# Differential attention: three-part bf16 scores through DRAM, against fp32 scores in 32-row tiles

**Trace summary.** One profiled execution on the slowest core, in us unless ns is written; L12 is line 12 of the kernel. 1 busy time (PEld: TensorE's weight loads), 2 busy tenths in 40 slices (PEclk: granted clock), 3 DMA queues, 4 the chain that ended last, 5 costly groups with the idle time before them and its releaser, 6 DMA issues. The chain is left out here.

```text
span 574.7 us, 5672 instructions; the slowest of 8 cores (563.9 to 574.7 us)
## 1 busy us (share of the span) xinstructions
PE 438.9 (76%) x1960; PEld 193.1 (34%) x1960; DVE 289.8 (50%) x541; ACT 214.1 (37%) x428; POOL 151.4 (26%) x166
## 2 busy tenths in 40 slices
PE   1498897933798785898897869358978877789885
PEld 1153352411333331343233424224534433234223
DVE  3435954724845673684667692431445434532340
ACT  2114313410254562664565454144322314242330
POOL 4191340400642312644542370330010010000000
PEclk9989999975877996997999895569667558797996
DMA  8920000391293166017600000000000000000001
GB/s 257 347 89 1 1 1 0 83 145 19 78 143 51 62 84 83 2 42 125 83 2 1 2 2 1 0 2 0 1 0 1 1 0 0 1 0 1 0 0 29
DMA packets 11773, 25.02 MB, mean 44 GB/s; under 512 B 3232, under 2 KB 9568, under 8 KB 11232
## 3 DMA queue, kind: packets, MB, share of 16 engines
q1 hardware_dynamic: 11504, 24.50, 20.8%
q10 hardware_dynamic: 240, 0.15, 0.1%
HBM read 19.38 MB, written 5.11 MB: 43 GB/s over the span
## 5 line engine op out<-in xcount | busy, mean ns | idle before, releaser
L1069 DVE TENSOR_REDUCE a_nmx<-a_s 128x2 f32<-128x768 f32 x96 | 89.8, 951 | 41.0 <-PE a_s L897 40.7
L1005 ACT ACTIVATE a_et<-a_st 128x384 f32<-128x384 f32 x192 | 84.3, 493 | 61.3 <-PE a_st L911 59.3
L1716 DVE TENSOR_TENSOR k_gw<-k_gl,k_w 128x768 f32<-128x768 f32 x32 | 30.5, 953 | 48.9 <-PE k_a L1472 38.5
L1661 ACT ACTIVATE k_gl<-k_l 128x768 f32<-128x768 f32 x36 | 29.1, 811 | 52.1 <-PE k_l L1578 52.1
L897 PE MATMUL a_s<-n_ke,n_qe 96*128 96x384 bf16 x96 | 27.6, 382 | 19.1 <-PEq L74 14.7
L1578 PE MATMUL k_l<-k_hTr,w 64*128 64x384 f32 x144 | 39.7, 611 | 1.6 <-ACT k_r1wTf L1616 1.6
L911 PE MATMUL a_st<-a_qe,a_ke 99*128 99x384 bf16 x96 | 28.9, 365 | 13.0 <-DMA a_qe<-a_nT 7.0
L911 PE MATMUL a_st<-n_qe,n_ke 99*128 99x384 bf16 x96 | 29.3, 366 | 5.2 <-ACT a_et L1005 4.0
L1472 PE MATMUL k_a<-k_gw,w 128*64 128x384 f32 x128 | 30.8, 566 | 0.0
L897 PE MATMUL a_s<-a_ke,a_qe 96*128 96x384 bf16 x96 | 25.5, 348 | 6.0 <-DMA a_ke<-n_scratch 3.4
L923 PE MATMUL a_av<-a_et,a_val 128*32 128x384 f32 x192 | 24.2, 585 | 0.5
(11 more groups left out here) (378 smaller groups left out, 799.9 us busy)
## 6 DMA issues: line engine op xcount, KB each, us to landing
n_scratch<-n_parts SPq DMA_DIRECT2D x16, 288.0 KB, 2.3
w<-pack_dram SPq DMA_DIRECT2D x1, 3920.0 KB, 31.3
n_qe<-n_scratch SPq DMA_DIRECT2D x12, 192.0 KB, 6.7
n_ke<-n_scratch SPq DMA_DIRECT2D x12, 192.0 KB, 11.0
a_qe<-n_scratch SPq DMA_DIRECT2D x12, 192.0 KB, 6.9
a_ke<-n_scratch SPq DMA_DIRECT2D x12, 192.0 KB, 13.4
x_r<-x_dram SPq DMA_DIRECT2D x1, 2048.0 KB, 10.9
t_x<-x_dram SPq DMA_DIRECT2D x1, 2048.0 KB, 19.6
```

Source lines behind the costliest of these rows:

```text
L1005: act.activation(ET[g % 2][:, 2 * a + m, j, :], st_ps[m][:, 0:L], ACT.Exp).then_inc(s["ex"], 1)
L1069: v.tensor_reduce(nmx[g % 4][:, ic, a, :], s_ps[t % 2][:, :, 0:L], AX_X, ALU.max, negate=True).then_inc(s["mx"], 1)
L1661: act.activation(gl[tile % 3][:, :, :], l_ps[at % 2][:, :, 0:L], ACT.Gelu).then_inc(s["l_used"], 1)
L1716: v.tensor_tensor(gw[e % 2][:, :, :], gl[(NE * n + e) % 3][:, :, :], w_ps[:, 0:L].unsqueeze(1).broadcast_to([128, 2, L]), ALU.mult).then_i ...
```

**Timings so far.**

| | before |
|---|---|
| median of 3 runs | 577.93 us (574.23 to 578.24) |
| the profiled execution | 576.56 us, span 574.7 us on the slowest core |
| PE busy | 438.9 us (76%), 1960 instructions |
| DVE busy | 289.8 us (50%), 541 |
| ACT busy | 214.1 us (37%), 428 |
| POOL busy | 151.4 us (26%), 166 |
| mean granted TensorE clock of that core | 0.829 of full speed |

**Task.**

```python
q = x @ Wq;  k, v = split(x @ Wkv)          # 16 half heads of 16 channels; v: 8 heads of 32
q = q * 16 ** -0.5
attn = softmax(q @ k.T)                     # 384 x 384 for each of 16 half heads
attn = attn[:, :, 0] - lam * attn[:, :, 1]  # two half heads make one head
out = layer_norm(attn @ v) * (1 - LAMBDA_INIT) * sigmoid(x @ Wg + bg)
x = out @ Wout + bout                       # the residual is added here in the kernel
# then: experts, gate loop, experts again
```

**Change tried.** Queries and keys stay fp32 in SBUF. The projection's weights are padded so that each half head's 16 channels (and for the keys a row of ones) start at a multiple of 32 partitions: four half heads, a group, in one tile of 128 partitions, so eight projections an image in place of four. A score product works on 32 of the 128 rows of the array. The negated maxima are written by VectorE into row 16 of each 32 of a tile of zeros, transposed in fp32, and added to the queries by VectorE as they leave PSUM. All DMA of the stage goes, and GpSimd's splitting. The shifted scores of a unit are issued ahead of the scores for the maxima, in the other two of the four row tiles; AHEAD is 8. The tasks are placed anew.

```diff
-    by_channel = lambda m: m.reshape(64, 2, 8, DH).transpose(0, 1, 3, 2)
-    put("aqk", by_channel(w["L0_attn_Wq"]))
-    put("aqk", by_channel(w["L0_attn_Wkv"][:, :INNER]), 0, INNER)
+    padded = np.zeros((65, QK, 2, 4, ROW), f32)
+    by_row = lambda m: m.reshape(64, QK, 4, DH)
+    padded[0:64, :, 0, :, 0:DH] = by_row(w["L0_attn_Wq"])
+    padded[0:64, :, 1, :, 0:DH] = by_row(w["L0_attn_Wkv"][:, :INNER])
+    padded[64, :, 1, :, DH] = 1
+    put("aqk", padded)
...
-                sp.wait_ge(s["e_qe"], 192)
-
...
-    AHEAD = 14
+    AHEAD = 8
...
+        def frame(n):
+
+            tasks = {4: ("nt", GROUPS * n + 1), 10: ("nt", GROUPS * n + 2), 16: ("nt", GROUPS * n + 3),
+                     9: ("ot", GROUPS * n), 15: ("ot", GROUPS * n + 1), 21: ("ot", GROUPS * n + 2)}
+            if n + 1 < B:
+                tasks |= {22: ("nt", GROUPS * n + 4), 2: ("ht", n + 1), 17: ("vg", n + 1, 0), 18: ("vg", n + 1, 1), 19: ("vg", n + 1, 2)}
+                tasks |= {u: ("qk", n + 1, c) for c, u in enumerate((5, 6, 7, 8, 11, 12, 13, 14))}
...
-        PRIMING = {2: ("ht", 1), 4: ("qk", 1, 0), 6: ("qk", 1, 1), 8: ("nt", 0), 10: ("qk", 1, 2), 12: ("qk", 1, 3)}
+        PRIMING = {7: ("nt", 0)}
...
+        def unit_of_shifted(t):
+
+            return t // U, t // ROWS, (t % ROWS) // 2, 1 - t % 2
...
                 def scores(t):
                     n, g, ic, a = unit_of_scores(t)
-                    hd = 2 * (g % GROUPS) + a
-                    if t % U == 0 and n >= 1:
-                        pe.wait_ge(s["qe"], 192 * n)
+                    c = g % GROUPS
+                    if t % ROWS == 0 and n >= 1:
+                        pe.wait_ge(s["qk"], 2 * QK * (n - 1) + 2 * c + 2)
                     if t >= 2:
                         pe.wait_ge(s["mx"], t - 1)
                     for m in range(2):
-                        mm = pe.matmul(s_ps[t % 2][:, m, 0:L], qe[n % 2][0:96, 2 * hd + m, 128 * ic:128 * ic + 128], ke[n % 2][0:96, 2 * hd + m, :],
+                        rows = slice(ROW * (2 * a + m), ROW * (2 * a + m) + ROW)
+                        mm = pe.matmul(s_ps[t % 2][:, m, 0:L], qT[n % 2][rows, c, 128 * ic:128 * ic + 128], kT[n % 2][rows, c, :],
                                        start=True, stop=True)
                     mm.then_inc(s["s_ps"], 1)
 
                 def shifted_scores(t):
-                    n, g, j, a = unit_of_scores(t)
-                    hd = 2 * (g % GROUPS) + a
+                    n, g, j, a = unit_of_shifted(t)
+                    c = g % GROUPS
                     if t % ROWS == 0:
-                        pe.wait_ge(s["nx"], 16 * g + 16)
-                    if t == U:
-                        pe.wait_ge(s["ones1"], 1)
+                        pe.wait_ge(s["qs"], g + 1)
                     for m in range(2):
                         if t >= 1:
                             pe.wait_ge(s["ex"], 2 * t + m - 1)
-                        pe.matmul(st_ps[m][:, 0:L], ke[n % 2][:, 2 * hd + m, 128 * j:128 * j + 128], qe[n % 2][:, 2 * hd + m, :],
+                        rows = slice(ROW * (2 * a + m), ROW * (2 * a + m) + ROW)
+                        pe.matmul(st_ps[m][:, 0:L], kT[n % 2][rows, c, 128 * j:128 * j + 128], qS[g % 2][rows, :],
                                   start=True, stop=True).then_inc(s["st"], 1)
...
                     if name == "nt":
-                        pe.wait_ge(s["nlo"], m + 1)
-                        if m == 0:
-                            pe.wait_ge(s["ident"], 1)
+                        pe.wait_ge(s["mx"], ROWS * m + ROWS)
+                        pe.wait_ge(s["pad"], 2)
                         for j in range(NT):
-                            mm = pe.matmul(misc[0:12, 128 * j:128 * j + 128], np_[m % 2][:, j].rearrange("p a b -> p (a b)"), identb[:, :],
-                                           start=True, stop=True)
+                            mm = pe.transpose(misc[:, 128 * j:128 * j + 128], nmx[m % 2][:, j].rearrange("p a b -> p (a b)"), W("ident"))
                         mm.then_inc(s["nt_ps"], 1)
...
                 for t in range(LAST + 1):
+                    if t < END:
+                        shifted_scores(t)
                     if t + AHEAD < END:
                         scores(t + AHEAD)
-                    if t < END:
-                        shifted_scores(t)
                     if t >= 3 and t % 2 and (t - 3) // ROWS < ALL_GROUPS:
                         outputs((t - 3) // ROWS, (t - 3) % ROWS // 2)
...
-                        act.mul(parts[:, c, 0, :], misc[:, 0:L], DH ** -0.5 if c < 2 else 1.0).then_inc(s["hi"], 1)
+                        act.mul((kT if c % 2 else qT)[m % 2][:, c // 2, :], misc[:, 0:L], 1.0 if c % 2 else DH ** -0.5).then_inc(s["qk"], 1)
...
+                    if name == "nt":
+                        v.wait_ge(s["nt_ps"], m + 1)
+                        if m >= 2:
+                            v.wait_ge(s["st"], 2 * ROWS * (m - 1))
+                        v.tensor_tensor(qS[m % 2][:, :], misc[:, 0:L], qT[m // GROUPS % 2][:, m % GROUPS, :], ALU.add).then_inc(s["qs"], 1)
```

More of the change, by code:

```diff
@@ L86, in _ @@
             sp.wait_ge(stored, 16)
-Q_PARTS, K_PARTS = (0, 0, 0, 1, 1, 2), (0, 1, 2, 0, 1, 0)
-KR = 96 + 3
+QK, ROW = HEADS // 2, 32
 def front_buffers(nc, ctx):
@@ L100, in front_buffers @@
     front["hn"], front["hT"] = sb("hn", [128, NT + 1, C]), sb("hT", [128, L])
[L101 to L104, removed]
+    front["qT"], front["kT"] = (sb(n, [128, QK, L]) for n in ("qT", "kT"))
     front["val"], front["th"] = (sb(n, [128, NT, INNER]) for n in ("val", "th"))
-    front["scratch"] = nc.dram_tensor("n_scratch", (3, 2, 2, 128, L), BF16, kind="Internal").ap()
     return front
[L110 to L123, removed]
 def tok_stage(nc, mem, x, pack, txt):
@@ L172, in tok_stage @@
             ex z rz rzx p1 p2 v_ps vs b_ps b_used agg agb o_ps po o_done
-            fold_ps fold e_ones0 e_vsum e_vneg e_vcent e_vw e_pad e_one e_sm e_nm e_hc e_hs e_ssq e_ve e_rs e_hn e_ps e_ht e_hi e_rest e_mid e_lo e_val e_q_dram e_k_dram e_qe""")
-        FRONT = [("ht", 0)] + [("qk", c) for c in range(4)] + [("vg", c) for c in range(NT)]
+            fold_ps fold e_vsum e_vneg e_vcent e_vw e_pad e_one e_sm e_nm e_hc e_hs e_ssq e_ve e_rs e_hn e_ps e_used""")
+        FRONT = [("ht", 0)] + [("qk", c) for c in range(2 * QK)] + [("vg", c) for c in range(NT)]
+        FRONT_AT = [(0,), (1,), (2, 3), (4,), (5, 6), (7,), (8, 9), (10, 11)]
         front_ps = [(ahead_ps, stats_ps, misc)[j % 3] for j in range(len(FRONT))]
@@ L210, in _ @@
                 sp.wait_ge(s["txt"], 16)
[L211 to L216, removed]
-                sp.wait_ge(s["e_qe"], 192)
             @block.gpsimd
             def _(pl):
-                pl.memset(front["zero"][:, :], 0.0)
                 pl.memset(front["hn"][:, NT, :], 0.0)
@@ L234, in attention_front @@
                     pl.tensor_tensor(front["rs"][:, :], front["ve"][:, :], half[:, 0:NT], ALU.pow).then_inc(s["e_rs"], 1)
[L235 to L241, removed]
                 def patch_means(m, k, i):
@@ L319, in attention_front @@
                     hT, bank = front["hT"], front_ps[j]
+                    if j >= 1:
+                        pe.wait_ge(s["e_used"], max(j - 2, 1))
                     if name == "ht":
@@ L351, in output @@
                     if n == PAIRS - 1:
-                        pe.wait_ge(s["e_val"], NT)
+                        pe.wait_ge(s["e_used"], len(FRONT))
                     pe.wait_ge(s["rp"], n + 1)
@@ L414, in body @@
                         if last:
-                            attention_front(c)
+                            for j in FRONT_AT[c]:
+                                attention_front(j)
                     if not last:
@@ L457, in attention_front @@
                     if name == "ht":
-                        act.copy(front["hT"][0:64, :], bank[0:64, 0:L]).then_inc(s["e_ht"], 1)
+                        act.copy(front["hT"][0:64, :], bank[0:64, 0:L]).then_inc(s["e_used"], 1)
                     if name == "qk":
-                        act.mul(front["parts"][:, c, 0, :], bank[:, 0:L], DH ** -0.5 if c < 2 else 1.0).then_inc(s["e_hi"], 1)
+                        act.mul(front["kT" if c % 2 else "qT"][:, c // 2, :], bank[:, 0:L], 1.0 if c % 2 else DH ** -0.5).then_inc(s["e_used"], 1)
                     if name == "vg":
                         act.copy(front["val"][:, c, :], bank[:, 0:INNER])
-                        act.activation(front["th"][:, c, :], bank[:, INNER:2 * INNER], ACT.Tanh, scale=0.5).then_inc(s["e_val"], 1)
+                        act.activation(front["th"][:, c, :], bank[:, INNER:2 * INNER], ACT.Tanh, scale=0.5).then_inc(s["e_used"], 1)
                 def prologue():
@@ L659, in body @@
                             ahead(n + 1, 1 - k, c)
-                        if 1 <= c <= 4 and last:
-                            attention_rest(c - 1)
                     v.wait_ge(s["agg"], CH * n + CH + 2)
```

(157 more changed lines are left out.)

35 lines of the change are left out of this document (4 added, 31 removed), and 10 rows, old and new, of the table FRAMES.

**Effect.** Change in run time: +0.5%.

The changed kernel takes 579.24 us (median of 20 runs, 576.12 to 581.16) against 577.08 us for the kernel before on the same chips (20 runs); the ratio is 1.005, with a 95% interval of 1.0027 to 1.0074. The prediction was 543 us.

The account below looks back on a forecast made before the run. TensorE's work per unit was taken to set the loop's time. 577.9 - 14 (gap) + 3 (projections) - 7 (priming) - 22 (loop) = 538, plus 5 for waits: 543 us, 8 in 10 between 522 and 574.

Parts of the forecast that it names:

- the wait for the scratch transfers between the stages would go: Between token stage and first score product: the gap of about 14 us goes, less 3 us for four more projections.
- priming, the maxima made ahead of the loop, would fall from 19.4 to 12 us: Before the loop: 8 units of maxima in place of 14, without split or transposed DMA, 7 us less.
- four fp32 products would share the array in four row tiles: In the loop: two shifted products and two for the maxima overlap, 0.65 to 1.15 us a unit.
- The strongest way to the other side: 32-row tiles don't share the array: 3.5 us a unit, loop 338, kernel about 696 us; slower by over 1%: 0.11.
- a unit would cost 1.85 to 1.9 us and the loop 180: Loop of 96 units: scores, half an output group (0.32) and tasks (about 0.6) on TensorE; loop 22 us shorter.
- the highest cost that the forecast allowed: Upper end of the loop's cost a unit, 1.6 to 2.05 us.
- the likeliest sum: In the loop: scores, half an output group and tasks together likeliest cost 1.85 to 1.9 us a unit.
- the clock would stay as now: In the loop: unit price assumes the present clock; a lower granted clock at 2.4 us a unit would end near 590.

**Why the prediction was wrong.**

The main cause: the change frees TensorE of its waits for DMA and GpSimd, and TensorE spends what it frees on fp32 score products. With the same row tiles, order and tasks but queries, keys and shift in bf16 the kernel took 538.25 us; with them in fp32 it takes 579.24 us, against 577.08 us before. So everything else in the change is worth about 39 us, and the fp32 products cost 41. The forecast of 543 us was missed mainly in the loop, from the first exponential to the last (96 units, 24 an image; a unit is two score products for the maxima and two shifted ones, with their share of the rest): 180 us were forecast and 209.5 measured on the median core, 199.6 before. About 20 of those 29.5 us are the price of a unit at full clock, about 10 are the last image, which took 57.5 us.

- **That the wait for the scratch transfers between the stages would go: right, too large.** 14 us less 3 us of extra projections were forecast. The 14 us were read on the slowest core, where the gap shrank from 13.8 to 1.3 us; on the other seven it had been only 8.8 to 12.8. The token stage ends 2 us later, and on the median core the first score product comes 7.8 us sooner, not 11.
- **That priming, the maxima made ahead of the loop, would fall from 19.4 to 12 us: too large.** It takes 15.4 us. Eight units of maxima are done after 11.6 us, at 136.3 us; the first shifted query is added only at 139.52 us, because VectorE does the next image's norm and some constants ahead of it, and TensorE waits 4 us. On the median core the first exponential follows the first score product only 1.6 us sooner than before. The forecast counted the maxima and left VectorE's queue out.
- **That four fp32 products would share the array in four row tiles: right.** The strongest way to the other side was that they don't. They take 0.86 us together; when the shifted pair was put into the same two row tiles as the other pair, the pairs took 0.75 and 0.74 us one after the other, the median core's loop rose by 50 us and the kernel took 654.41 us. The Trainium skill, "TensorEngine Tiling (Array Packing)", Key Properties, says that tiles operate independently; the trace agrees, with those 0.86 against 1.49 us.
- **That a unit would cost 1.85 to 1.9 us and the loop 180: wrong, and the step that failed.** It costs 2.08 us at full clock, just above the highest cost that the forecast allowed, 2.05, and the loop grew by 9.9 us on the median core where 22 less was forecast. Start to start, in a queue that alternates between 32-row tiles, column tiles and the whole array, the four score products take 0.86 to 1.17 us, the value products 0.78, a projection of 384 columns 0.84, one of 512 columns 1.05. With 11 transposes of 0.48, 8 projections of 0.84, 3 of 1.05 and an output product of about 1.5 the tasks come to 0.69 us a unit, where 0.6 was forecast; half a value product comes to 0.39, priced at 0.32, half of the 0.65 us of streaming; and the scores to about 1.0, inside their forecast range of 0.65 to 1.15 but above the 0.93 to 0.98 that the likeliest sum used. That is 0.2 us a unit, 20 us in 96. For the projection 0.65 us was a true price in the old queue: between score products over the whole rows of the array it held TensorE for 0.65 to 0.71 us. In the changed queue the same projection takes 0.84, also when the score products beside it are bf16, so the 32-row tiles that make four score products cheap make a projection beside them dearer, by 0.13 to 0.19 us. The Trainium skill, "TensorEngine Tiling (Array Packing)", Key Properties, also says that changing the tiling mode drains the array; the trace agrees in that the projection's time grows with the changes beside it, 0.65 to 0.71 us with none, 0.75 with one, 0.84 with two, but it doesn't part a drain from a weight load that comes later.
- **That the clock would stay as now: not so in the middle, and in the change's favour.** The granted clock was 0.90 before from 206 to 306 us and 1.00 after from 190 to 290 us, with TensorE busy 41 of 50 us before and 48.5 after. In the last image it was 0.80 in both kernels, and there the new work is dear: 57.5 us on the median core against 47.7 before, with TensorE busy 50.2 of 58.4 us on the slowest core against 36.9 of 48.2. The whole growth of the loop lies in that image; the three ahead of it take 151.9 us together, 153.0 before. The forecast had one price for all 96 units and none for a last image at a lower clock.
- **What was left out.** The tail of attention grew by 4.4 us because two tasks of the third image were placed ahead of the last value products. And in the last image the last shift stood behind 4.3 us of routing arithmetic on VectorE: TensorE stood for 2.7 us. With that arithmetic one unit later the loop was 5.4 us shorter on the median core, but the kernel, 577.41 us, can't be told apart from the change: its two slowest cores began attention 3 us late and lost the rest in later stages that neither edit touches. The half clock at the end of attention doesn't hang on that wait alone: from 336 to 352 us two cores were granted 0.50 and 0.53 with the wait, and 0.50 both without it. Without the wait the last image still took 51.9 us against the 47.7 of the kernel before; the rest of its growth stays open, since no run parts the fp32 products at half clock from the placing of the tasks.
- **The order of issue** was not priced and is worth little: with the scores for the maxima first again the kernel took 581.2 us, an interval that overlaps, with the same loop on the median core. How far the maxima run ahead (8 units for 14) and where the tasks stand was changed too, and no run parts these from the rest.

So the sum comes to, on the median core: -7.8 at the boundary, -1.6 in priming, +9.9 in the loop, +4.4 in the tail, -2.0 in the untouched rest, +2.9 us in all. The measured medians of the kernels differ by 2.2.

**What to carry to other kernels.**

An engine with idle time is not one with spare time: before work is moved to it, add up its queue group by group, start to start in a trace where such groups alternate, not at their streaming time; here 0.2 us a unit took 20 us off a forecast gain of 22 in the loop, and a last image at a lower clock, priced like the others, took 10 more. A new tiling also changes the price of what stands between its products: read it off before and after a switch. Row tiles make four short fp32 contractions cost about what one does, so the layout that pairs them is worth it (50 us of the loop here on the median core, 75 of the kernel's time), but fp32 streaming is dear when the queue is full: the same layout in bf16, at less accuracy, was 41 us faster. After such a move look at the new bottleneck's rare waits (a late operand behind an unrelated block on another engine), since here 5 us of the loop went with one of 2.7 us.

**What the runs showed of the hardware.**

- Four fp32 matmuls of 32 rows and 384 columns in four row tiles: 0.86 us start to start at full clock; two pairs in two row tiles: 1.49 us; four in bf16: 0.27 us.
- A single fp32 matmul of 384 columns between other tilings held TensorE for 0.84 us, about as long as four of 32 rows together. Between products over the whole rows of the array it held it for 0.65 to 0.71 us, and with bf16 products in 32-row tiles beside it again for 0.84.
- The same program gave loops of 256.6 and 284.8 us on two cores of one execution (the pairs in the same row tiles). The slow core was granted half clock in four slices of 16.3 us, priming (six tenths busy in the page) and the three after it, although TensorE was busy nine tenths or more of those three; why it stayed low for longer there than on the other cores stays open.
- TensorE's granted clock was 1.00 in the steady loop with TensorE busy 48.5 of 50 us. In the last image it fell: from 336 to 352 us it was 0.50 to 0.53 on three cores, behind a wait of 2.7 us; with that wait taken away it was 0.50 on two cores, 0.62 on the slowest and 0.73 on another.
